# Storing transformed tiles from every second Gram tile, with two homes for their high part

## What was changed

Tiles are taken in the order 0, 4, 1, 5, 2, 6, 3, 7, so that own tiles (0 to 3) and the other core's alternate. An own tile's high part lies in `high_low`, the next tile's in a second home `high_other`, for which the ring of loads shrinks from 20 to 14 chunks. The low part keeps one home. The store of an own tile is split into low, then high; in DRAM both are interleaved by slot, so each store writes runs of 192 fp16 values, 384 bytes, where the whole store before wrote both parts in one run. DVE waits for the low store before it writes the next tile's low parts; ACT waits for the high store only at the own tile after that. Loads still go through SP's queue, behind the stores, and wait for the squares of their slot too.

The first two banks of every tile are transformed unscaled and scaled by ACT and DVE; of the next tile's squares ACT makes seven between the banks and five after them; its sum, root and scale are made during the Gram products. The first two transposing loads move from the third stage's start to the Gram stage's last tile. In the third stage, SP issues the output stores of an inversion before the transposing loads of the tile after next, and the turned copies of `W` are made in five pieces instead of two whole ones.

```diff
-SQ_EARLY = 8
-SUM_AT, ROOT_AT = 19, 20
-XRING = 20
+SQ_EARLY = 7
+SUM_ENTRY, TOTAL_ENTRY, SCALE_ENTRY = 9, 11, 14
+XRING = 14
+TILE_ORDER = [n // 2 + OWN * (n % 2) for n in range(TILES)]
+def unscaled(n):
+    return BANKS_EARLY if n else UNSCALED
...
-        high_low = sb("high_low", [P, SLOTS, 2, CH], F16)
-        high, low = high_low[:, :, 0, :], high_low[:, :, 1, :]
+        high_low = sb("high_low", [P, 2, SLOTS, CH], F16)
+        low = high_low[:, 1]
...
-        big = sb("big", [P, XRING * CPAIRS * TILE])
+        RING_END = XRING * CPAIRS * TILE
+        big = sb("big", [P, RING_END + SLOTS * CH // 2])
+        high_other = big[:, RING_END:].bitcast(F16).rearrange("p (s c) -> p s c", c=CH)
+        def high_of(n):
+            return high_other if n % 2 else high_low[:, 0]
...
-        kept = nc.dram_tensor("kept", (OWN, P, SLOTS * 2 * CH), F16)
+        kept = nc.dram_tensor("kept", (OWN, P, SLOTS, 2, CH), F16)
...
+                def keep(n):
+                    sp.wait_ge(dc_low, n + 1)
+                    to = kept.ap()[TILE_ORDER[n]]
+                    sp.dma_start(to[:, :, 1, :], low).then_inc(low_stored, 16)
+                    sp.dma_start(to[:, :, 0, :], high_of(n)).then_inc(high_stored, 16)
                 for i in range(TILES * CHUNKS):
                     if i >= XRING:
                         sp.wait_ge(dft_ready, 2 * (i - XRING) + 2)
+                        sp.wait_ge(sq_done, i - XRING + 1)
...
-                    sp.dma_start(xring[:, i % XRING], x_gram[i // CHUNKS, CHUNK_ORDER[i % CHUNKS]]).then_inc(x_in[i % XRING], 16)
-                    t, last = divmod(i - XRING + 1, CHUNKS)
-                    if last == 0 and 1 <= t <= OWN:
-                        sp.wait_ge(dc_low, t)
-                        sp.dma_start(kept.ap()[t - 1], flat16).then_inc(stored, 16)
+                    sp.dma_start(xring[:, i % XRING],
+                                 x_gram[TILE_ORDER[i // CHUNKS], CHUNK_ORDER[i % CHUNKS]]).then_inc(x_in[i % XRING], 16)
+                    if i >= XRING and (i - XRING) % (2 * CHUNKS) == CHUNKS - 1:
+                        keep((i - XRING) // CHUNKS)
...
+                keep(TILES - 2)
+                sp.wait_ge(gram_ready, (TILES - 1) * ENTRIES)
+                sp.wait_ge(low_stored, 16 * OWN)
+                sp.wait_ge(high_stored, 16 * OWN)
+                for c in range(LOADS // 2):
+                    load(sp, 0, c)
...
-                        if b == 0 and t:
-                            act.wait_ge(gram_ready, t * ENTRIES)
-                            if t <= OWN:
-                                act.wait_ge(stored, 16 * t)
+                        if b == 0:
+                            act.wait_ge(fwd_scaled, t + 1)
+                            if t >= 2:
+                                act.wait_ge(gram_ready, (t - 1) * ENTRIES)
+                            if t and t % 2 == 0:
+                                act.wait_ge(high_stored, 8 * t)
...
-                        if t + 1 < TILES:
-                            if t == 0 and b % 3 and 2 * (b // 3) + b % 3 - 1 < CHUNKS:
-                                squares(1, [2 * (b // 3) + b % 3 - 1])
-                            if t and b % 3 == 2 and SQ_EARLY + b // 3 < CHUNKS:
-                                squares(t + 1, [SQ_EARLY + b // 3])
-                            if b == ROOT_AT:
-                                take_root(t + 1)
+                        if t + 1 < TILES and b >= 5 and b % 3 == 2:
+                            squares(t + 1, [(b - 5) // 3])
...
-                    if t + 2 < TILES:
-                        squares(t + 2, range(SQ_EARLY))
+                    if t + 1 < TILES:
+                        squares(t + 1, range(SQ_EARLY, CHUNKS))
+                        take_root(t + 1)
...
+                    if t % 2:
+                        dve.wait_ge(low_stored, 8 * (t + 1))
...
+                        if n == SUM_ENTRY and t + 1 < TILES:
+                            sum_chunks(t + 1)
+                        if n == SCALE_ENTRY and t + 1 < TILES:
+                            make_scale(t + 1)
...
-                    if kind == "mix" and t + 1 < OWN:
-                        for c in range(LOADS // 2 * h, LOADS // 2 * (h + 1)):
+                    if kind == "mix" and t + 1 < OWN and (h or t == 0):
+                        for c in range(LOADS // 2 * h if t == 0 else 0, LOADS // 2 * (h + 1)):
                             sp.wait_ge(mix_ready, UNITS * t + UNITS // LOADS * (c + 1))
-                            load(t + 1, c)
+                            load(sp, t + 1, c)
...
-                dve.wait_ge(w_high, GROUPS_K)
-                dve.tensor_scalar(W[0:CB, :, 4, :], W[CB:P, :, 0, :], 0.5, None, ALU.mult).then_inc(w_turned, 1)
-                dve.tensor_copy(W[CB:P, :, 4, :], W[0:CB, :, 2, :]).then_inc(w_turned, 1)
+                    if g in TURN_AFTER:
+                        ks = slice(2 * TURN_FROM[g], 2 * g + 2)
+                        dve.tensor_scalar(W[0:CB, ks, 4, :], W[CB:P, ks, 0, :], 0.5, None, ALU.mult)
+                        dve.tensor_copy(W[CB:P, ks, 4, :], W[0:CB, ks, 2, :]).then_inc(w_turned, 1)
```

More of the change, by code:

```diff
@@ L155, in build @@
         both_ready, w_high, w_low, w_turned = sem("both_ready"), sem("w_high"), sem("w_low"), sem("w_turned")
-        stored, hl_in = sem("stored"), [sem(f"hl_in{c}") for c in range(LOADS)]
+        low_stored, high_stored, hl_in = sem("low_stored"), sem("high_stored"), [sem(f"hl_in{c}") for c in range(LOADS)]
         mix_ready, mix_left, turned, inv_ready, o_done = (
@@ L211, in square_of_means @@
             link(dve, dve.scalar_tensor_tensor(out=dst, in0=T, scalar=-PATCHES / POS, in1=dst, op0=ALU.mult, op1=ALU.add))
-        big = sb("big", [P, XRING * CPAIRS * TILE])
+        RING_END = XRING * CPAIRS * TILE
[3 more added lines that the diff above has]
+            return high_other if n % 2 else high_low[:, 0]
         little = region[:, GRAM_END + SLOTS * CB // 2:]
-        xring = big[:].rearrange("p (i q n) -> p i q n", i=XRING, q=CPAIRS)
+        xring = big[:, 0:RING_END].rearrange("p (i q n) -> p i q n", i=XRING, q=CPAIRS)
         junk = little[:, 0:CPAIRS * TILE].bitcast(F16).rearrange("p (i n) -> p i n", i=2)
@@ L222, in build @@
         tscale = sb("tscale", [P, TILES, 4])
-        kept = nc.dram_tensor("kept", (OWN, P, SLOTS * 2 * CH), F16)
+        kept = nc.dram_tensor("kept", (OWN, P, SLOTS, 2, CH), F16)
         gtA = big[:, 0:FROWS * CH].rearrange("p (k c) -> p k c", c=CH)
-        plainA = big[:, 7680:7680 + FREQS * CD].rearrange("p (k c) -> p k c", c=CD)
-        gtB = big[:, 16384:16384 + FROWS // 2 * CH].rearrange("p (g c) -> p g c", c=CH)
-        flat16 = high_low[:].rearrange("p s a c -> p (s a c)")
+        plainA = big[:, 11520:11520 + FREQS * CD].rearrange("p (k c) -> p k c", c=CD)
+        gtB = big[:, 7680:7680 + FROWS // 2 * CH].rearrange("p (g c) -> p g c", c=CH)
+        flat16 = high_low[:].rearrange("p a s c -> p (a s c)")
         flat32 = flat16.bitcast(F32)
@@ L247, in build, with ps_sum @@
         cols_bb = slice(2 * CH, 2 * CH + 2 * CB)
-        ps_sum = psG[0][:, 0:1]
+        def ps_sum(n):
+            return (psD[3] if n else psG[0])[:, 0:1]
         ps_shift, ps_shift_col = psG[1][:, 0:CH], psG[1][:, CH:CH + 2]
@@ L270, in filter_row, with load @@
             return filter_rows[layer:layer + 1].rearrange("o (k c) -> o k c", c=CH)[:, ks, :]
+        def load(sp, t, c):
+            cols = slice(2 * CH * LOAD * c, 2 * CH * LOAD * (c + 1))
+            sp.dma_start_transpose(hl[:, LOAD * c:LOAD * (c + 1)].rearrange("p s x n -> p (s x) n"),
+                                   kept.ap()[t].rearrange("n s a c -> n (s a c)")[:, cols]).then_inc(hl_in[c], 16)
         with nc.Block() as block:
@@ L278, in _ @@
                         sp.wait_ge(dft_ready, 2 * (i - XRING) + 2)
+                        sp.wait_ge(sq_done, i - XRING + 1)
                     if i == XRING:
                         sp.wait_ge(fwd_scaled, 1)
-                    sp.dma_start(xring[:, i % XRING], x_gram[i // CHUNKS, CHUNK_ORDER[i % CHUNKS]]).then_inc(x_in[i % XRING], 16)
-                    t, last = divmod(i - XRING + 1, CHUNKS)
-                    if last == 0 and 1 <= t <= OWN:
-                        sp.wait_ge(dc_low, t)
-                        sp.dma_start(kept.ap()[t - 1], flat16).then_inc(stored, 16)
+                    sp.dma_start(xring[:, i % XRING],
+                                 x_gram[TILE_ORDER[i // CHUNKS], CHUNK_ORDER[i % CHUNKS]]).then_inc(x_in[i % XRING], 16)
+                    if i >= XRING and (i - XRING) % (2 * CHUNKS) == CHUNKS - 1:
+                        keep((i - XRING) // CHUNKS)
                 sp.wait_ge(rows_turned, 1)
                 sp.dma_start(by_frequency.ap()[0], turned_rows[:]).then_inc(rows_out, 16)
+                keep(TILES - 2)
[4 more added lines that the diff above has]
+                    load(sp, 0, c)
                 sp.wait_ge(rows_out, 16)
```

(86 more changed lines are left out.)

## The computation

```python
# x: (4, 192, 256, 256); w0, w1: (192, 192); f0, f1: filters (192, 1, 1, 8, 5)
def conv(x, w_proj, fft_filter):                 # 8x8 patches
    y = einsum('oc,bchw->bohw', w_proj, x)
    yp = patches(y)                              # b, c, 32, 32, 8, 8
    yp = irfft2(rfft2(yp) * fft_filter, s=(8, 8))
    return unpatch(yp)

def gn(v, G=32, eps=1e-5):                       # normalize over 6 channels x H x W
    return (v - mean) / sqrt(var + eps)

x = x + conv(gn(x), w0, f0)
x = x + conv(gn(x), w1, f1)
```

## The kernel as it stood

| | |
|---|---|
| median of 3 runs | 766.46 us (763.97 to 775.6) |
| profiled execution | 770.28 us, span 768.3 us, slowest of 8 cores (751.8 to 768.3 us) |
| PE busy | 612.6 us (80%) |
| DVE, ACT, POOL busy | 465.1 us (61%), 365.1 us (48%), 120.7 us (16%) |
| ACT L334 (high parts) waiting for the DMA of `kept` | 62.6 us, 4 times, longest 15.9 |
| PE L397 (transform) waiting for DVE L528 (low parts) | 38.4 us, 10 times, longest 9.6 |
| store of `kept` | 4 of 6144 KB, median 23.4 us from issue to landing |
| transposing loads of `kept` | 16, median 10.3 us to landing, 7880 ns each on SP's queue |
| DVE L1035, L1036 (turned copies of `W`), in the chain | 1.85 us, 1.86 us |

### Profiler output for the unedited kernel

The page is one execution under the profiler, slowest core; times in us unless marked ns, Lnnn a source line. Parts: engine busy times, 40 slices in busy tenths (PEclk is TensorE's granted clock), DMA queues, the critical chain, the costliest instruction groups (busy, mean ns, idle before and its releaser), DMA issues. The chain is left out here.

```text
span 768.3 us, 15089 instructions; the slowest of 8 cores (751.8 to 768.3 us)
## 1 busy us (share of the span) xinstructions
PE 612.6 (80%) x6261; PEld 547.6 (71%) x6261; DVE 465.1 (61%) x960; ACT 365.1 (48%) x674; POOL 120.7 (16%) x101
## 2 busy tenths in 40 slices
PE   3388497895987989999965775886996798699673
PEld 3388497895987989999954663775993495496541
DVE  0366385883765868788888868753486048138160
ACT  4884372762736757543307301333443544545544
POOL 0410410603205050504370002000000000000000
PEclk9599799897997999999985787898887588689888
DMA  8979599695895646251416334005999679673507
GB/s 260 343 249 344 177 317 286 183 362 152 258 331 172 192 135 196 84 104 52 157 38 128 93 92 124 0 1 108 212 175 243 250 145 235 278 140 135 220 27 302
DMA packets 127335, 140.28 MB, mean 183 GB/s; under 512 B 101844, under 2 KB 107428, under 8 KB 126372
## 3 DMA queue, kind: packets, MB, share of 16 engines
q1 hardware_dynamic: 126178, 137.67, 61.8%
q10 hardware_dynamic: 1090, 1.65, 0.8%
HBM read 63.78 MB, written 50.36 MB: 149 GB/s over the span
## 5 line engine op out<-in xcount | busy, mean ns | idle before, releaser
L397 PE MATMUL ps<-region,big 128*128 128x128 f32 x1504 | 185.6, 286 | 42.1 <-DVE high_low L528 38.4
L397 PEld LDWEIGHTS ps<-region,big 128*128 128x128 f32 x1504 | 181.1, 202 | 44.5 <-issue 44.0
L1045 DVE STREAM_TRANSPOSE big<-big 128x1024 f32<-128x1024 f32 x48 | 102.3, 2238 | 117.3 <-ACT big L729 117.3
L334 ACT ACTIVATE high_low<-ps 128x504 f16<-128x504 f32 x188 | 107.2, 597 | 127.4 <-DMA kept<-high_low 62.6
L838 PE MATMUL ps<-region,high_low 128*128 128x192 f16 x1280 | 129.4, 275 | 15.1 <-ACT wts L740 15.1
L838 PEld LDWEIGHTS ps<-region,high_low 128*128 128x128 f16 x1280 | 126.8, 110 | 20.2 <-issue 19.3
L528 DVE SCALAR_TENSOR_TENSOR high_low<-high_low,ps 128x504 f16<-128x504 f16 x188 | 125.3, 669 | 0.0
L370 POOL TENSOR_SCALAR region<-high_low 128x504 f16<-128x504 f16 x64 | 92.0, 1467 | 173.0 <-ACT high_low L334 173.0
L443 PE MATMUL ps<-high_low 128*128 128x192 f16 x512 | 106.6, 246 | 3.8 <-DVE high_low L528 1.5
L312 ACT ACTIVATE region<-big 128x1024 f16<-128x1024 f32 x96 | 101.5, 1058 | 15.6 <-DMA big<-x_gram 15.0
L445 PE MATMUL ps<-high_low 128*128 128x192 f16 x512 | 106.6, 247 | 0.0
(11 more groups left out here) (175 smaller groups left out, 600.3 us busy)
## 6 DMA issues: line engine op xcount, KB each, us to landing
big<-x_gram SPq DMA_DIRECT2D x96, 512.0 KB, 5.5
kept<-high_low SPq DMA_DIRECT2D x4, 6144.0 KB, 23.4
out<-big SPq DMA_DIRECT2D x24, 512.0 KB, 3.6
out<-wts SPq DMA_DIRECT2D x24, 512.0 KB, 3.9
big<-by_frequency SPq DMA_DIRECT2D x1, 3840.0 KB, 16.2
big<-filter_rows SPq DMA_DIRECT2D x3, 768.0 KB, 5.0
big<-by_frequency SPq DMA_DIRECT2D x2, 960.0 KB, 10.2
big<-filter_rows SPq DMA_DIRECT2D x1, 1536.0 KB, 7.9
```

What stands on the lines that cost most here:

```text
L334: act.activation(high[:, 1:, first:first + CHB], psD[b % 4].rearrange("p (q a s) -> p s (q a)", a=2, s=SLOTS)[:, 1:, :], ACT.Copy, scale=f ...
L397: mm = pe.matmul(psD[b % 4][:, P * q:P * (q + 1)], xring[:, i % XRING, 4 * (b % 2) + q, :], fwd_sb[:] if n < UNSCALED else fwd_scale[:, t ...
L1045: dve.transpose(v, v).then_inc(turned, 1)
```

## A guess before measuring

PE was taken to set the Gram stage's pace, but for ACT's four waits on the store; gains of 13, 8, 3, 10 and 3 us sum to 37 us, from 766.5 to about 730 us, between 702 and 764.

## Timing with the edit

The edit saved 4.8% of the run time.

The kernel after took 727.91 us (727.29 to 729.72, 4 runs). Its ratio to the kernel before is 0.9516, with a 95% interval of 0.9477 to 0.9555: about 5% faster. In the runs made later for the experiments the kernel before had a median of 766.3 us, so the difference is 38 us. (The profiled executions differ by a little more, as the one of before, 770.28 us, lies above that median.) In some executions the cores of one die are granted a lower clock and the time is longer; the ratios and intervals leave those out.

What follows compares the result with a forecast made beforehand.

Steps and rivals of the forecast that it cites:

- the main mechanism: Gram stage: ACT's high parts no longer wait for the 6 MB store to land, four waits costing some 33 us.
- the squares of the third chunk would wait: Gram stage: that chunk's load, queued behind both halves of the store, leaves about 5 us of stall per own tile.
- The store's rate with 384-byte runs: Gram stage stores: estimated at 230 GB/s when full, so both halves take some 28 to 30 us.
- the stalls: Gram stage: about 5 us of stall per own tile where 8.2 us were, 13 us gained.
- ACT's early banks: Gram stage: ACT has its first banks done when the products end, 1 us or so in 8 tiles, 8 us gained.
- The head start: Gram stage: the same term as ACT's early banks, 8 us gained.
- fewer squares in the first tile: Gram stage: fewer squares between the banks of the first tile, 3 us gained.
- stores ahead of transposing issues: Third stage: output stores no longer behind transposing issues of 3.21 and 7.48 us, likewise at the second inversion, 10 us gained.
- The turned copies: End of the second stage: turned copies of W shrink from 3.7 us to about 1, 3 us gained.

## Afterwards

### Why the prediction came out right, and where its terms were off

**The main cause.** The gain is the second home for the high part: ACT no longer waits for an own tile's store to land before it writes the next tile. With that wait alone put back, the kernel took 766.37 us, the time of the kernel before (766.3), against 727.91 us with the change. With the store's halves apart in DRAM, in long runs, the same wait cost 36.9 us, 714.78 to 751.71. The alternating order of the tiles, which lets a store last into the next tile, was not undone by itself and counts as part of it; with the wait put back it stayed, and the Gram stage was still 9.4 us longer than in the kernel before. Nor were the smaller ring and the moved squares and scale undone by themselves.

The other parts of the change nearly cancel. Undone alone, the new order of issues in the third stage was worth 10.9 us and the turned copies in pieces 4.4 us (of unclear cause), while the short runs of the store cost 13.1 us and the earlier place of the first transposing loads 2.4 us: 38.5 + 10.9 + 4.4 - 13.1 - 2.4 is 38.3 us, beside the 38 measured.

The prediction had the main mechanism, its sign, and the total (37 us, 730 us; 38 us were measured). That the total fits within 1 us is luck: its parts were off by more, and they offset each other.

**What is left of the store's cost.** The forecast was that the squares of the third chunk would wait, since its load is queued behind both halves of the store, at about 5 us a tile. On core 5 they waited 5.61, 4.97 and 4.17 us after the first three own tiles and not at all after the last; by the tiles' times that is 7.7, 7.5 and 5.6 us above the 38.2 us of a tile that did not wait. The store's rate with 384-byte runs was estimated at 230 GB/s; the window in which the last own tile's stores were alone showed 239 GB/s. With long runs in DRAM, a kernel that mixes wrongly ordered slots but moves the same bytes, the time was 714.78 us: the short runs cost 13.1 us, which the change pays for its gain. What they cost is not only the rate. The second store held SP's queue for 9.8 to 12.0 us and the first load behind it for another 11.3 to 12.1, which the prediction left out. The Trainium skill, "DMA: Bandwidth & Descriptors", section "Specifications", gives 512 bytes as the least transfer for full rate, below which the DMA engines read, modify and write. The trace agrees that runs of 384 bytes are slower: stores alone moved 239 GB/s at a DMA share of 1.08, in long runs 309 GB/s at 0.85.

**Mis-sized: the stalls.** The prediction took 3 us of gain (a wait of 8.2 us before, of 5 after) for each of the four tiles that follow own ones, 13 us, and 1 us each for ACT's early banks, so 17. They gave 22.7 us: 3.3, 2.9, 5.8 and 10.6. Two things were wrong. Behind the last own tile's store no chunk is left to load, so its wait went whole: 48.7 us became 38.1. And the 8.2 us of the wait before were taken against a tile of 41.1 us, the longest of the three that did not wait (41.1, 39.4 and 37.8).

**The head start and the first tile.** 1 us a tile for ACT's early banks and 3 us for fewer squares in the first tile were forecast. The tiles after another's tile took 38.2 to 38.9 us where tiles without the wait took 37.8 to 41.1, 2.8 us less over three tiles; the first tile's high part was complete at 57.3 us and not 62.3, 5 us. The Gram stage as a whole lost 32.4 us in the mean of the cores; the sum had 24.

**Left out of the sum: the second stage.** It took 7.3 us longer. DVE waited 5.6 us on core 5, 4.7 in the mean of the cores, for the filter rows of the first layer. They are now asked for only after the first two transposing loads have been issued (15.84 us of SP's queue), and these wait for the last store to land, at 335.8 us; the last rows landed at 377.6 us. The prediction says nothing of it. With the transposes back behind the rows the kernel took 725.53 us, so their place accounts for 2.4 to 3.1 us in the time and 3.2 us between DVE's first filter product and the first mixing matmul. With long runs, where the last store landed at 314.3 us, the wait was 0.6 us in the mean, so the slow store has a part in it. The rest of the 7.3 us was not isolated.

**The third stage.** 10 us for stores ahead of transposing issues were forecast; with the old order alone the kernel took 738.79 us, so 10.9 us come from the order. The stage shrank by 15.6 us. A part of the rest is TensorE's clock in the profiled execution before: in the first 41 us of mixing, cores 4 and 5 were granted 0.79 and 0.81 and took 49.2 and 48.2 us for the first tile's mixing, the other cores, at 0.93 to 0.97, 41.7 to 42.9 us; after, the eight cores took 41.9 to 42.9. That is 1.6 us of the mean over 8 cores. What is beyond it was not traced.

**The turned copies.** 3 us were forecast for making them in pieces. With whole copies the kernel took 732.3 us, 4.4 us more, but mixing began at the same time in both (503.0 and 502.9 us), and from the first filter product to it the whole copies took 129.5 us against 131.7. So no gain of the second stage showed where the term was placed. What the kernel took longer lies in the third stage, where the granted clock was lower (0.85 to 0.91 against 0.93 to 0.96 in its first 40 us); why is open.

### What to carry to other kernels

When a buffer is kept waiting by its own store, a second home for the part that is written first takes the store off the path, even if the store becomes slower by it. Ask then what is queued behind the store on the same queue, and for which tile that queue is empty: the gain differs from tile to tile. A change of layout that cuts stores into short runs has a price of its own, which one run with long runs and wrong contents can show.

### What was not expected

- A store with 384-byte runs holds SP's queue while it is issued: 9.8 to 12.0 us for the second half on core 5, 0.42 to 1.96 us for the same bytes in long runs. Loads behind it can't even be issued in that time, and the first load behind it holds the queue for 11.3 to 12.1 us more.
- The stores alone moved 239 GB/s in short runs at a DMA share of 1.08, and 309 GB/s in long runs at 0.85. With loads beside them the windows showed 244 to 293 GB/s and 382 GB/s.
- DVE slows down beside POOL: two products that take 1.53 us otherwise took 3.90 us beside POOL's TENSOR_TENSOR of 3.37 us, on all 8 cores, and an operation on 2 elements a partition took 2.34 us in place of 0.16. Moving the filter rows only moved this collision: with the rows early it falls on the small operations, as before the change, with the rows late on the products.
